# Work of VectorE in a packed block-diagonal attention handed to ScalarE, GpSimd and TensorE

**Profiler page.** How to read it: one execution, slowest core, us unless ns; L and a number is a source line. 1 busy time by engine, 2 the same in 40 slices (tenths; PEclk the granted TensorE clock), 3 DMA queues, 4 the chain that set the end, 5 groups by cost and what they waited for, 6 DMA issues and landing times.

```text
span 149.7 us, 3326 instructions
## 1 busy us (share of the span) xinstructions
PE 139.4 (93%) x1311; PEld 108.9 (73%) x1317; DVE 104.1 (70%) x216; ACT 80.3 (54%) x162; POOL 58.8 (39%) x77
## 2 busy tenths in 40 slices
PE   7999999999999979799687999998999999999992
PEld 6669989998778868678576788885475866644481
DVE  0199835637677899599989999757989999430131
ACT  3202333358877968868796874843598734410000
POOL 7800000079300053132552708992667993330000
DMA  5799999559200000000000000000000000011112
GB/s 178 231 420 418 403 410 416 213 159 426 122 0 4 0 7 0 4 0 4 0 4 0 2 0 4 0 0 2 0 4 0 0 0 0 7 70 70 70 70 70
DMA packets 3903, 14.18 MB, mean 95 GB/s; under 512 B 560, under 2 KB 816, under 8 KB 3504
## 3 DMA queue, kind: packets, MB, share of 16 engines
q1 hardware_dynamic: 3888, 13.98, 24.2%
HBM read 12.67 MB, written 1.31 MB: 93 GB/s over the span
## 4 chain that ended last, share of the span: by engine, by line
PE 68%; DVE 20%; ACT 4%; POOL 3%; issue 2%; DVEq 0%; POOLq 0%
PE bank L953 46%; PE o_ps L953 17%; DVE ssum L766 4%; DVE e L759 3%; DVE mx L756 3%; PE bank L1081 2%; PE bank L1097 2%; DVE squ L912 1%; ACT qt L521 1%; DVE ms L776 1%; POOL a L401 1%; DVE kt L737 1%; DVE v L740 1%; POOL e L398 1%; PE o_ps L973 1%
## 5 line engine op out<-in xcount | busy, mean ns | idle before, releaser
L453 POOL TENSOR_TENSOR gl<-squ,gh 128x384 f16<-128x384 f32 (+1 forms) x20 | 18.8, 955 | 11.7 <-ACT gh L589 11.7
L953 PE MATMUL bank<-zth,qfc 128*128 128x256 f16 (+2 forms) x84 | 22.2, 293 | 1.1 <-DVE ztl L809 1.0
L953 PE MATMUL bank<-ztl,qfc 128*128 128x256 f16 (+2 forms) x84 | 22.3, 293 | 0.0
L953 PE MATMUL o_ps<-qproj,gh 128*128 128x512 f16 (+1 forms) x60 | 19.6, 344 | 0.0
L953 PE MATMUL o_ps<-qproj,gl 128*128 128x512 f16 (+1 forms) x60 | 19.5, 343 | 0.0
L953 PE MATMUL bank<-wc,wqkv_s 128*128 128x129 f32 x160 | 19.3, 274 | 0.0
L953 PEld LDWEIGHTS bank<-wc,wqkv_s 128*128 128x128 f32 x160 | 18.7, 191 | 0.6 <-issue 0.5
L398 POOL TENSOR_TENSOR e<-e,ratio 128x480 f32<-128x480 f32 (+2 forms) x7 | 5.6, 799 | 31.4 <-DVE ratio L770 31.4
L643 ACT ACTIVATE rel<-bank 128x384 f32<-128x384 f32 (+1 forms) x20 | 8.7, 435 | 10.5 <-PE bank L953 10.5
L953 PE MATMUL bank<-kt,qt 64*60 64x60 f32 (+1 forms) x352 | 11.7, 217 | 1.9 <-ACT qt L521 0.9
L500 ACT ACTIVATE mt<-bank 128x258 f32<-128x258 f32 x10 | 3.9, 387 | 17.6 <-PE bank L953 17.6
(11 more groups left out here) (150 smaller groups left out, 330.5 us busy)
## 6 DMA issues: line engine op xcount, KB each, us to landing
wqkv_s<-wqkv SPq DMA_DIRECT2D x10, 512.0 KB, 9.3
fc_raw<-w_fc SPq DMA_DIRECT2D x4, 640.0 KB, 8.0
proj_raw<-w_proj SPq DMA_DIRECT2D x2, 1280.0 KB, 7.6
wo_s<-wo SPq DMA_DIRECT2D x1, 1024.0 KB, 15.4
out<-orow SPq DMA_DIRECT2D x4, 256.0 KB, 2.0
pt_wcol<-xw SPq DMA_DIRECT2D x1, 576.0 KB, 3.7
wpos<-w_pos SPq DMA_DIRECT2D x1, 258.0 KB, 2.7
b_b<-b SPq DMA_DIRECT2D x1, 256.0 KB, 5.8
```

The costliest lines, as they stand in the source:

```text
L453: pool.tensor_tensor(gl[:, c, t0 * P:t1 * P], squ[k % 3][:, 0:(t1 - t0) * P], gh[:, c, t0 * P:t1 * P], ALU.subtract).then_inc(gl_rdy, 1)
L953: return pe.matmul(o, l, r, start=start, stop=stop, skip_group_check=True)
```

**Starting point.**

- median of 3 runs: 151.9 us (151.58 to 152.3)
- the profiled execution: 151.53 us, span 149.7 us
- granted TensorE clock: 1.0 of full speed
- busy PE / PEld: 139.4 us (93%) / 108.9 us (73%)
- busy DVE / ACT / POOL: 104.1 us (70%) / 80.3 us (54%) / 58.8 us (39%)
- chain that ended last: PE 68%, DVE 20%, ACT 4%, POOL 3%, issue 2%

**Task.**

```python
h = einsum('bnp,dp->bnd', patches, W) + b          # tok
# attention on layernorm(h): q, k have 2*8 halves of 64, v 8 heads of 64
q, k, v = x @ wq.T, x @ wk.T, x @ wv.T
attn = softmax(q k^T / sqrt(dh) + causal)          # per sequence, 10 x 10
attn = attn[:, :8] - attn[:, 8:] * lmbda
o = attn @ v
o = o * rsqrt(mean(o*o over each 8 of a head's 64) + 1e-6) * (1 - L_INIT)
h = h + o @ wo.T
# FFN on layernorm(h); t(w) = sign(w) where |w| > 0.7*mean|w|, times mean|w|
h = h + relu(x @ t(w_fc).T)**2 @ t(w_proj).T
```

**Change tried.**

- The list `fill` hands out three projections behind each of the first five groups and one behind the sixth (before 2, 3, 3, 2, 3, 3).
- The three late v tiles (T >= 3) are evacuated by ScalarE with a plain copy; their bias is added on TensorE by two products with one row of ones (`cvh`, `cvl`, split by GpSimd).
- The sums of squares of the first two tiles move from VectorE to GpSimd, as three additions each; the third stays on VectorE, at the eleventh group.
- The mask of groups 2 to 5 (counted from 0) is copied into PSUM by ScalarE ahead of the exponential of the group two before; TensorE leaves out its mask product there and waits for that copy.
- The pieces of the proj weight's signs on ScalarE start two groups later; one more piece stands behind the attention, and the last stands around the third `z_hi`.

The new addresses and semaphores are left out, and the change of name in VectorE's `evacuate`.

```diff
 FC_POOL = (1, 2)
 FC_DVE = {1: 3, 3: 4}
 PROJ_DVE = {k + 7: k for k in range(HC)}
-PROJ_ACT = {3: 0, 4: 0, 5: 1, 6: 1, 7: 2, 8: 2}
+PROJ_ACT = {5: 0, 6: 0, 7: 1, 8: 1}
+MASK_ACT = (2, 3, 4, 5)
 QK_ORDER = [c for j in range(NPAIR) for c in (j, NPAIR + j)]
 
 
...
         n_uses = len(uses)
         n_second = n_uses - (NT - 3)
 
-        fill = [n_first + (n_second - n_first) * i // HALF_G[0] for i in range(HALF_G[0] + 1)]
+        fill = [min(n_first + 3 * i, n_second) for i in range(HALF_G[0] + 1)]
         fill += range(n_second + 1, n_uses + 1)
         fill += [n_uses] * (NG + 1 - len(fill))
 
-        def is_q(u):
-            return uses[u][0] == "qk" and uses[u][2] < NPAIR
+        def by_act(u):
+            kind, half, c = uses[u]
+            return c < NPAIR if kind == "qk" else half >= 3
 
         def evacuated(u):
 
-            n = sum(is_q(w) for w in range(u + 1))
-            return (q_ev, n) if is_q(u) else (kv_ev, u + 1 - n)
+            n = sum(by_act(w) for w in range(u + 1))
+            return (q_ev, n) if by_act(u) else (kv_ev, u + 1 - n)
 
         def groups(half):
             return (0, HALF_G[0]) if half == 0 else (HALF_G[0], NG)
...
             for i in range(2):
                 last = pool.memset(a[i][:, :, :, GTOK:], 0.0)
             last.then_inc(pads_rdy, 1)
+            pool.wait_ge(cv_rdy, 1)
+            pool.wait_ge(bias_rdy, 1)
+            pool.wait_ge(kv_ev, n_first - sum(by_act(u) for u in range(n_first)))
+            pool.tensor_copy(cvh[0:1, :], cv_b[0:1, :]).then_inc(cvh_rdy, 1)
+            pool.wait_ge(cvh_rdy, 1)
+            pool.tensor_tensor(cvl[0:1, :], cv_b[0:1, :], cvh[0:1, :].bitcast(F32), ALU.subtract).then_inc(cvl_rdy, 1)
+            def sum_squares(T):
+                w = osq[T % 2][:, :, :, :].rearrange("p g j (c d) -> p (g j c) d", d=RMSW)
+                pool.wait_ge(on_rdy, T + 1)
+                link(pool.tensor_tensor(w[:, :, 0:4], w[:, :, 0:4], w[:, :, 4:8], ALU.add))
+                link(pool.tensor_tensor(w[:, :, 0:2], w[:, :, 0:2], w[:, :, 2:4], ALU.add))
+                pool.tensor_tensor(ms[:, 2 * T:2 * T + 2].rearrange("p g j c -> p (g j c)").unsqueeze(2),
+                                   w[:, :, 0:1], w[:, :, 1:2], ALU.add).then_inc(msp_rdy, 1)
+
             for b in range(len(SUM_PARTS)):
                 combine(b)
+                if b in (1, 2):
+                    sum_squares(b - 1)
             for T in range(2, NT):
                 normalize(T)
 
...
 
             def evacuate(u0, u1):
                 for u in range(u0, u1):
-                    if is_q(u):
-                        _, half, c = uses[u]
+                    if by_act(u):
+                        kind, half, c = uses[u]
+                        if kind == "v":
+                            evacuate_v(u)
+                            continue
                         g0, g1 = groups(half)
                         t0, t1 = g0 * GTOK, min(g1 * GTOK, TOK)
                         act.wait_ge(ring_mm, u + 1)
                         act.activation(qt[:, c, t0:t1], ring[u % 3][:, 0:t1 - t0],
                                        ACT.Identity, bias=bias_column(half, c)).then_inc(q_ev, 1)
+
+            def evacuate_v(u):
+                act.wait_ge(ring_mm, u + 1)
+                act.activation(v[:, uses[u][1], :], ring[u % 3], ACT.Copy).then_inc(q_ev, 1)
 
             evacuate(0, 3)
             m_hi(NPC - 1)
...
 
             def exps(g):
                 act.wait_ge(d_rdy, g + 1)
+                if g + 2 in MASK_ACT:
+                    act.activation(s_acc[g % 2].rearrange("p (c k) -> p c k", k=GP)[:, :, 0:GTOK], mask[:, :, 0:GTOK],
+                                   ACT.Copy).then_inc(seed_rdy, 1)
                 eg = e[:, g % 4, :, 0:live(g)]
                 act.activation(eg, eg, ACT.Exp, scale=rq8[:, g:g + 1]).then_inc(e_rdy, 1)
 
...
 
             def output(T):
                 act.wait_ge(av_mm, T + 1)
-                if T >= 2:
-                    act.wait_ge(ms_rdy, T - 1)
+                if 2 <= T < 4:
+                    act.wait_ge(msp_rdy, T - 1)
+                elif T >= 4:
+                    act.wait_ge(ms_rdy, T - 3)
                 n_gp = len(gps(T))
                 o_ = o_ps[:, 0:n_gp, 0:NHP * DH].rearrange("p g (j d) -> p g j d", d=DH)
                 act.activation(osq[T % 2][:, 0:n_gp, :, :], o_, ACT.Square)
...
             o_transposed(1)
             rms_root(1)
             output(4)
-            sign_proj(3)
+            sign_proj(2)
             scale_keys(5)
             o_transposed(2)
-            abs_proj(3)
+            abs_proj(2)
             output(5)
             rms_root(2)
             o_transposed(3)
-            sign_proj(4)
+            sign_proj(3)
             o_transposed(4)
             z_root(0)
-            abs_proj(4)
+            abs_proj(3)
             z_row(0)
             z_row(1)
             o_transposed(5)
...
             z_hi(0)
             z_hi(1)
             z_row(2)
+            sign_proj(4)
             z_hi(2)
+            abs_proj(4)
             for k in range(2 * HC):
                 half, c = divmod(k, HC)
                 n_tok = (FFN_TILES[half][1] - FFN_TILES[half][0]) * P
...
                 w = span(ROOTS[b])
                 s0 = ssum[:, w, 0:NHP]
                 link(dve.scalar_tensor_tensor(epss[:, w, :], s0, RMS_EPS / (1 - L_INIT) ** 2, s0, ALU.mult, ALU.mult))
-                dve.wait_ge(ms_rdy, ROOTS[b][1])
+                dve.wait_ge(msp_rdy, 2)
+                dve.wait_ge(ms_rdy, ROOTS[b][1] - 2)
                 e2 = epss[:, w, :].rearrange("p g j -> p (g j)").unsqueeze(2)
                 dve.scalar_tensor_tensor(nx[:, w].rearrange("p g j c -> p (g j) c"),
                                          ms[:, w].rearrange("p g j c -> p (g j) c"), 1.0 / RMSW / (1 - L_INIT) ** 2,
...
                     sums(g // 2 - 1)
                 if g == NG - 2:
                     sums(sum_part(NG - 3))
-                if g >= 6 and g % 2 == 0:
-                    sum_squares((g - 6) // 2)
+                if g == 10:
+                    sum_squares(2)
                 if g == 3:
                     dve.wait_ge(abs_rdy, KD)
                     dve.tensor_reduce(psm[:, 0:1], part[:, 0, 0:KD], AX.X, ALU.add).then_inc(ab_rdy, 1)
...
                         xl = pl[:, 2 * T:2 * T + 2, :].rearrange("p g q -> p (g q)")
                         mm(o, xh, mh[:, 4 * D:], True, False)
                         mm(o, xh, ml[:, 4 * D:], False, False)
-                        last = mm(o, xl, mh[:, 4 * D:], False, True)
+                        last = mm(o, xl, mh[:, 4 * D:], False, T < 3)
+                        if T >= 3:
+                            pe.wait_ge(cvl_rdy, 1)
+                            mm(o, ones[0:1, :].bitcast(F32R), cvh[0:1, :], False, False)
+                            last = mm(o, ones[0:1, :].bitcast(F32R), cvl[0:1, :], False, True)
                     last.then_inc(ring_mm, 1)
 
             pe.wait_ge(zeros, 1)
...
             def scores(g):
                 if g in (0, HALF_G[0]):
                     u = (2 * NPAIR if g == 0 else n_second) - 1
-                    nq = sum(is_q(w) for w in range(u + 1))
+                    nq = sum(by_act(w) for w in range(u + 1))
                     pe.wait_ge(q_ev, nq)
                     pe.wait_ge(kv_ev, u + 1 - nq)
-                if g >= 2:
-                    pe.wait_ge(d_rdy, g - 1)
-                mm(s_acc[g % 2], ident_b[:, :], mask[:, :, :].rearrange("p c k -> p (c k)"), True, False)
+                if g in MASK_ACT:
+                    pe.wait_ge(seed_rdy, MASK_ACT.index(g) + 1)
+                else:
+                    if g >= 2:
+                        pe.wait_ge(d_rdy, g - 1)
+                    mm(s_acc[g % 2], ident_b[:, :], mask[:, :, :].rearrange("p c k -> p (c k)"), True, False)
                 n = live(g)
                 t = slice(g * GTOK, g * GTOK + n)
                 for c in range(NPAIR):
```

More of the change, by code:

```diff
@@ L188, in audio_block @@
         qproj = at("qproj", [P, HC, D], F16, rm)
+        cvh = at("cvh", [P, D], F32R, rm + 6144)
+        cvl = at("cvl", [P, D], F32R, rm + 8192)
         qfc = at("qfc", [P, KD, HID], F16, region(2 * KD * HID))
@@ L244, in audio_block @@
         dv_rdy, cv_mm, cv_rdy = sem("dv_rdy"), sem("cv_mm"), sem("cv_rdy")
+        cvh_rdy, cvl_rdy = sem("cvh_rdy"), sem("cvl_rdy")
         ring_mm, pads_rdy = sem("ring_mm"), sem("pads_rdy")
@@ L247, in audio_block @@
         kv_ev = sem("kv_ev")
+        seed_rdy = sem("seed_rdy")
         s_mm, d_rdy, e_rdy, rat_rdy, a_rdy = sem("s_mm"), sem("d_rdy"), sem("e_rdy"), sem("rat_rdy"), sem("a_rdy")
         at_mm, at_rdy, av_mm, on_rdy = sem("at_mm"), sem("at_rdy"), sem("av_mm"), sem("on_rdy")
+        msp_rdy = sem("msp_rdy")
         ms_rdy, msq_rdy, root_rdy, rms_rdy, on2_rdy = (sem("ms_rdy"), sem("msq_rdy"), sem("root_rdy"), sem("rms_rdy"),
```

**Estimate beforehand.** VectorE was taken to bound the attention. Of 3.2 us taken off it, about 1.0 us stays once ScalarE binds; with 1.0 us before it, about 2.0 us, estimated 1.8 us net: 150.1 us, range 149.0 to 151.3.

**Effect.** Slower: a run takes 0.81% more time than it did.

The changed kernel takes 153.23 us (median of 4 runs, 152.7 to 153.66) against 151.74 us before (151.56 to 152.3) on the same chip: a ratio of 1.0081, 95% interval 1.0052 to 1.011. It became slower: by 1.2 us going by that ratio, by 1.5 us between the two medians.

What follows compares the result with a forecast made beforehand.

Steps and rivals of the forecast that it cites:

- three evacuations with their bias: Late v tiles in the attention: three evacuations of 0.60 us each leave VectorE's chain, costing ScalarE about 0.6 us each.
- VectorE did bound these groups: In the attention, the chain of waits runs almost wholly on VectorE's maxima, subtractions and sums.
- 3.2 us were taken off its part of the chain: In the attention, three v evacuations and two sums of squares leave VectorE, all on the chain: 3.2 us.
- ScalarE as the next bound: Seventh to tenth exponential: 7.1 us of work plus three evacuations make 8.9 us on ScalarE, so only about 1.0 us gained.
- The two sums of squares: In the attention, two sums of 0.68 us each leave VectorE's chain.
- GpSimd did have room: In the attention, GpSimd has room for its new sums between combines.
- The 1.0 us ahead of the seventh group's maximum: Behind the sixth group's scores, one projection instead of three takes about 1.0 us off VectorE's 1.79 us wait.
- mask copies: First four groups: copies of 0.5 us each and one more q evacuation nearly fill ScalarE.
- the work behind the attention only shifted: After the last combine on GpSimd, mostly TensorE's own work, which should only shift.
- the late sign piece: Ahead of the FFN, the last sign piece fits into ScalarE's waits.
- The rival that was named: First four groups: masks and evacuations make ScalarE some 0.5 us late in each, losing 2 us: 152.7 us; slower, chance 0.08.

**Why the prediction was wrong.**

The prediction was 150.1 us (149.0 to 151.3), faster by 1.8 us; the kernel takes 153.23 us, slower by 1.2 us.

- **The main cause: a term that was left out.** The prediction moved three evacuations with their bias from VectorE to ScalarE and priced only those two engines. The bias itself had gone to TensorE, as six products, and stood nowhere in the sum. They lengthen TensorE's list by 0.75, 0.66 and 0.76 us for the three tiles, 2.2 us in all. The changed kernel without these products, which leaves the bias of the three tiles out of its result, took 151.81 us, beside 151.79 us for the kernel before; the kernel before with the move of v and its products alone took 152.92 us. So without the products the loss is gone, and with the move of v and its products alone it is there.
- **The step that let it pass: the next bound was looked for on ScalarE alone.** VectorE did bound these groups, as the prediction said, and 3.2 us were taken off its part of the chain. But a chain names only the engine that came last. TensorE was not far behind, as the stretch from the seventh to the eleventh maximum shows, in the kernel before and then in the changed one (us; busy time of PE, PEld, DVE, ACT, POOL; then clock, DMA share, GB/s):

```profile
62.52:74.69 12.17, 10.64 (x222) 8.63 (x225) 11.82 (x22) 8.45 (x15) 4.39 (x4) 1.00 0.01 3
62.74:75.89 13.15, 13.12 (x228) 9.15 (x229) 9.20 (x18) 11.09 (x19) 7.47 (x11) 1.00 0.01 3
```

  Of 12.17 us VectorE was busy for 11.82 and TensorE for 10.64. That left 1.5 us on TensorE, and the products put 2.2 us there: the stretch now takes 13.15 us, and TensorE is busy for 13.12 of them. Between 61 and 76 us VectorE's maxima waited 5.2 us for TensorE, before 1.8 us.
- **ScalarE as the next bound (8.9 us from the seventh to the tenth exponential, 1.0 us gained) would have held only without the products.** In the changed kernel that stretch took 10.28 us, and ScalarE idled in it. With the products away it took 72.56 - 64.08 = 8.48 us, and ScalarE was on the chain. Yet most of that gain did not reach the end: TensorE's filler products, which only keep it busy, wait for the last v evacuation there, the next scores stand behind them, and from the seventh to the eleventh maximum that kernel took 11.89 us. With v given back to VectorE and no products it was 11.31 us, so in these traces the move of the evacuations costs about 0.6 us even where the bias is free; the times of the two kernels, 151.81 and 151.7 us, do not tell them apart.
- **The two sums of squares (0.68 us each)** were worth less than their 1.36 us: with them and the first groups as changed, and v as before, the stretch from the seventh to the eleventh maximum was 12.17 - 11.31 = 0.86 us shorter in the trace, and the time was 151.7 us, which the runs do not tell from before (0.9945 to 1.0006). GpSimd did have room: its three additions took 0.73, 0.40 and 0.33 us between two combines.
- **The 1.0 us ahead of the seventh group's maximum did not come.** VectorE's wait there fell only from 1.79 to 1.55 us. The profile names no releaser for TensorE's wait ahead of the seventh group's scores, but by the code they need VectorE's own last evacuation behind the sixth subtraction, and that ended at 61.19 us, 0.10 us before TensorE went on. And what one projection instead of three gave there, the groups before had already cost: the sixth maximum came 0.75 us later and the seventh 0.08 us later, counted from the first (18.23 against 18.15 us). From 45.89 to 53.18 us the chain of the changed kernel runs on ScalarE, over mask copies of 0.57 us (the estimate was 0.5), exponentials, q evacuations and pieces of the FFN weights; in the kernel before, ScalarE is not on the chain in that stretch. With the old projection list and mask products, and v as changed, the kernel took 153.14 us: this part of the change makes no difference that the runs show.
- **What held:** the work behind the attention only shifted, 75.01 us from the eleventh maximum to the end in both traces, and the late sign piece shows no delay there. The rival that was named, masks that make ScalarE late in the first groups, gave 152.7 us, and that this lies near the measured time is luck: the lateness was there at the sixth maximum, but of its 0.75 us only 0.08 were left at the seventh, and the loss arose behind it.

A one-row product is no small one. Here is the changed kernel's tile of the bias's upper half (duration ns min/median/max, first and last start, form):

```profile
L991 PE MATMUL bank<-cvh,ones x3: 492/492/495, 63.5 to 70.4; 1*128 1x512 f32 x3
```

The v product over 128 rows of the same width takes 0.51 us as the first of its series, and 0.39 us as a later one, as the second bias product does. The Trainium skill, "TensorE: Matmul & The Clock Gate", section "Step-by-step: what each phase is for", says that throughput goes by the columns that are streamed and that for the weight load the row count does not matter; the trace agrees in the durations, with 492 ns for one row beside 510 ns for 128, and weight loads of 181 and 186 ns. It does not agree in the steps from start to start: 0.34 us behind the first one-row product, 0.23 us behind a later v product.

**What to carry to other kernels.**

Before an engine is relieved, look at the busy time of every other engine over the whole stretch: the gain ends at the next one, here TensorE with 10.64 of 12.17 us, and what the change itself puts on that engine counts against it. Follow each part of a moved operation to the engine where it lands, the bias that was fused into an evacuation for nothing included, and price it there. A vector that is added by a product with a row of ones took here about as long as a product over 128 rows of the same width.

**What the runs showed of the hardware that was not expected.**

In the stream the one-row products were dearer than the later v products of the same width. The three v products follow each other by 0.35 and 0.23 us; the step is 0.32 us from the last v product to the first one-row product, 0.34 us to the second and 0.32 us to the transpose behind. The weight loads of the changed kernel show a difference that goes with it:

```profile
62.97 0.19 PEld L991 LDWEIGHTS bank<-mh,pl 128*128 128x128 f32 x1
63.52 0.18 PEld L991 LDWEIGHTS bank<-cvh,ones 1*128 1x128 f32 x1 [0.37 <-issue]
```

The load for the third v product starts 0.23 us ahead of that product (63.20 us); the load for the first one-row product starts together with it (63.52 us). The same holds without one-row products where the rows change: in the kernel before, the apply over 60 rows comes 0.33 us behind a v product over 128, and its first load starts with it at 65.88 us. The step behind such a product is long as well: 0.34 us behind the first one-row product, 0.35 us behind the first v product, which follows the scores over 64 rows and whose load also starts with it. In these places the longer step goes with a change in the number of rows, not with the one row as such. That this is its cause was not tried.
